# End of the expert stage: last weights and last product in halves, biases added where the sums leave PSUM, banks of the last sum emptied batch by batch

**Trace summary.** One profiled execution on the slowest core, in us unless ns is written; L12 is line 12 of the kernel. 1 busy time (PEld: TensorE's weight loads), 2 busy tenths in 40 slices (PEclk: granted clock), 3 DMA queues, 4 the chain that ended last, 5 costly groups with the idle time before them and its releaser, 6 DMA issues.

```text
span 592.8 us, 7735 instructions
## 1 busy us (share of the span) xinstructions
PE 478.7 (81%) x3000; PEld 369.5 (62%) x3000; DVE 286.1 (48%) x760; ACT 236.0 (40%) x359; POOL 135.3 (23%) x160
## 2 busy tenths in 40 slices
PE   1749989989979989979989996869686476676671
PEld 1749979979969979969979985754222121122261
DVE  0346486775866775766676786533101000100063
ACT  3266484584584584584484574202100000000100
POOL 7033215213204213204215213000220220220200
PEclk9969999989989989989999997858877897777876
DMA  6952020020020020020000076324999999999438
GB/s 215 287 216 78 1 80 0 1 80 1 1 79 1 2 79 0 1 80 0 1 2 1 1 319 270 129 80 193 408 402 423 400 406 420 401 412 394 162 109 250
DMA packets 22381, 94.62 MB, mean 160 GB/s; under 512 B 4047, under 2 KB 7696, under 8 KB 17226
## 3 DMA queue, kind: packets, MB, share of 16 engines
q1 hardware_dynamic: 19346, 91.12, 40.0%
q10 hardware_dynamic: 1208, 2.66, 1.4%
q0 software_dynamic: 1792, 0.36, 0.3%
HBM read 88.46 MB, written 5.27 MB: 158 GB/s over the span
## 4 chain that ended last, share of the span: by engine, by line
PE 57%; DMA 20%; ACT 11%; DVE 5%; SPq 3%; issue 2%; POOL 0%; ACTq 0%; DVEq 0%
DMA STAGE<-in_ew 18%; PE PS L446 16%; PE PS L483 11%; PE PS L496 8%; ACT XD L715 4%; PE PS L650 3%; PE PS L673 3%; PE PS L523 2%; PE PS L522 2%; ACT CV L746 2%; PE PS L541 2%; PE PS L515 2%; SPq L262 2%; DVE H L1178 2%; DMA X<-in_xp 1%
## 5 line engine op out<-in xcount | busy, mean ns | idle before, releaser
L446 PE MATMUL PS<-Wt,XD 128*122 128x192 f32 x576 | 98.5, 332 | 12.7 <-ACT XD L715 12.7
L446 PEld LDWEIGHTS PS<-Wt,XD 128*122 128x122 f32 x576 | 94.5, 188 | 13.9 <-issue 12.6
L673 PE MATMUL PS<-STAGE,HG 128*32 128x384 f32 x384 | 63.7, 664 | 31.7 <-DMA STAGE<-in_ew 30.6
L926 DVE SCALAR_TENSOR_TENSOR CV<-PS,CHAN,CV 128x857 f32<-128x857 f32 (+2 forms) x72 | 79.8, 1108 | 18.6 <-ACT CV L746 16.9
L405 POOL TENSOR_TENSOR AG<-AG,CV 128x732 f32<-128x732 f32 x24 | 50.9, 2121 | 159.8 <-ACT CV L757 159.8
L673 PEld LDWEIGHTS PS<-STAGE,HG 128*32 128x32 f32 x384 | 17.6, 143 | 74.1 <-DMA STAGE<-in_ew 44.6
L496 PE MATMUL PS<-Wf,AG 128*122 128x192 f32 (+1 forms) x336 | 61.4, 338 | 2.7 <-POOL AG L407 2.7
L283 POOL DMA_DIRECT2D YB<-YS x56 | 30.0, 544 | 135.7 <-ACT YS L859 135.7
L650 PE MATMUL PS<-STAGE,XPD 128*32 128x384 f32 x384 | 49.6, 597 | 13.8 <-DMA STAGE<-in_ew 12.6
L496 PEld LDWEIGHTS PS<-Wf,AG 128*122 128x122 f32 (+1 forms) x336 | 56.8, 194 | 2.8 <-POOL AG L407 2.8
L1137 DVE TENSOR_TENSOR HB<-PS,b1T 128x64 f32<-128x64 f32 x48 | 7.1, 218 | 78.5 <-PE PS L660 78.5
(11 more groups left out here) (124 smaller groups left out, 780.4 us busy)
## 6 DMA issues: line engine op xcount, KB each, us to landing
STAGE<-in_ew SPq DMA_DIRECT2D x64, 1152.0 KB, 22.3
X<-in_xp SPq DMA_DIRECT2D x8, 1134.0 KB, 5.1
out<-H SPq DMA_DIRECT2D x4, 504.0 KB
out<-H ACTq DMA_DIRECT2D x4, 504.0 KB
YB<-YS POOLq DMA_DIRECT2D x56, 6.0 KB, 5.2
H<-in_txt SPq DMA_DIRECT2D x1, 672.0 KB
Wt<-in_wt SPq DMA_DIRECT2D x1, 576.0 KB, 4.0
PB<-in_pos SPq DMA_DIRECT2D x1, 544.5 KB
```

Source lines behind the costliest of these rows:

```text
L446: mm = nc.tensor.matmul(bank(E_BANK[q])[0:ROWS, k * D:(k + 1) * D], XD[:, c, j, a:a + ROWS], Wt[:, c, r, :], start=(c + r == 0), stop=(c + ...
L673: mm = nc.tensor.matmul(bank(Y_BANK + g % 2)[TILE * p:TILE * p + TILE, 0:2 * D], HG[:, j, 2 * B * p:2 * B * p + TILE], w, start=(j == 0), ...
L926: nc.vector.scalar_tensor_tensor(out=cv[:, d:SEQ], in0=wide(U_BANK[c])[:, 0:SEQ - d], scalar=CHAN[:, c, k:k + 1], in1=cv[:, d:SEQ], op0=AL ...
```

**Timings so far.**

| before | |
|---|---|
| time, median of 3 runs | 594.27 us (593.7 to 595.35) |
| the profiled execution's own time | 594.86 us |
| its span | 592.8 us |
| TensorE busy, share of the span | 81% |
| VectorE busy | 48% |
| ScalarE busy | 40% |
| chain that ended last, DMA `STAGE<-in_ew` | 18% of the span |
| ScalarE's DMA queue, in all | 1208 packets, 2.66 MB, 1.4% of 16 engines' span |
| DMA engines busy, 500 to 530 us and 570 to 580 us | 1.01 and 0.71 |
| last weights landed, last `w2` product ended | 556.1 us, 561.6 us |
| first store issued, last `H` sum ended | 571.9 us, 583.1 us |

**Reference program.**

```python
xs = jnp.einsum('bmd,bmnp->bnpd', xn, d)                       # 8 x 64 expert inputs of 192
h = jax.nn.gelu(jnp.einsum('bnpd,ndh->bnph', xs, w1) + b1[None, :, None, :], approximate=False)
ys = jnp.einsum('bnph,nhd->bnpd', h, w2) + b2[None, :, None, :]
y = jnp.einsum('bnpd,bmnp->bmd', ys, c)                        # back to 858 tokens a batch
...
h = h + y
```

**Modification.**

`send` waits for one more step of `ys_ready` where it sends the second half of the last group. The last unit is loaded by two DMAs of half its rows each, and the last product runs in two passes, pairs 0 and 1 and then pairs 2 and 3; the second waits for the second half-load ahead of its middle. `keep_y` goes from ScalarE to VectorE, adds `b2` there, and for the last group works in two halves. `b2` comes from a new tile `B2` of 32 rows for each pair, filled by GpSimd's queue with 4 broadcasts a group, 32 in all, in place of two loads into `b2e`. The four VectorE additions of `b2` to `YB` are gone, and TensorE itself waits for all sends. In the last sum VectorE takes the 4 results of one batch, then those of the next; the banks are 0 to 3 for the even batch and 4 to 7 for the odd one.

```diff
-        b2e = here("b2e", [P, D])
+        B2 = here("B2", [P, 2 * D])
...
+        def load_w2_part(sp, s, e0, r):
+            sp.dma_start(STAGE[:, s, :].rearrange("p (e n) -> p e n", e=2)[:, :, r.start * D:r.stop * D],
+                         ew2[e0:e0 + 2, :, :].rearrange("e (p r) d -> p e (r d)", r=KJ)[:, :, r.start * D:r.stop * D]).then_inc(staged[s] if r.start == 0 else in_half, 16)
+
         def send(eng, g, sent, pairs=range(PAIRS)):
-            eng.wait_ge(ys_ready, g + 1)
+
+            eng.wait_ge(ys_ready, g + 1 + (g == NG - 1 and pairs.start >= PAIRS // 2))
...
-        LAST = [(b + k, 2 * q, min(2, TILES - 2 * q)) for b in range(0, B, 2) for q in range(4) for k in range(2)]
+        LAST = [(b, 2 * q, min(2, TILES - 2 * q)) for b in range(B) for q in range(4)]
...
-                for k in range(SLOTS, EXP):
+                for k in range(SLOTS, EXP - 1):
                     sp.wait_ge(w_spent, k - SLOTS + 1)
                     load_unit(sp, k)
-                    if k == EXP - PAIRS:
-                        sp.dma_start(b2e[0:EXP, :], eb2).then_inc(in_b2, 16)
-                        sp.dma_start(b2e[EXP:P, :], eb2).then_inc(in_b2, 16)
-
-                send(sp, NG - 1, last_sent, range(0, PAIRS // 2))
+
+                sp.wait_ge(w_spent, EXP - SLOTS)
+                load_w2_part(sp, (EXP - 1) % SLOTS, EXP - 2, range(0, KJ // 2))
+                load_w2_part(sp, (EXP - 1) % SLOTS, EXP - 2, range(KJ // 2, KJ))
+
+                send(sp, NG - 1, last_sent, range(0, 1))
+                send(sp, NG - 1, last_sent, range(2, 3))
...
-                for g in range(NG - 1):
-                    send(pool, g, ys_sent[g % 2])
+                pool.wait_ge(xt_done, B)
+                for g in range(NG):
+                    wait(pool, ys_ready, g)
+                    for p in range(PAIRS):
+                        n = g * GROUP + 2 * p
+                        pool.dma_start(B2[TILE * p:TILE * (p + 1), :], eb2[n:n + 2, :].rearrange("(o k) d -> o (k d)", o=1).broadcast_to([TILE, 2 * D])).then_inc(in_b2, 16)
+                    if g < NG - 1:
+                        send(pool, g, ys_sent[g % 2])
...
-                    for j in range(KJ):
-                        for p in range(PAIRS):
-                            if j == 0:
-                                pe.wait_ge(staged[(u + p) % SLOTS], ((u + p) // SLOTS + 1) * 16)
...
+                    for pairs in ((range(PAIRS),) if g < NG - 1 else (range(0, 2), range(2, PAIRS))):
+                        for j in range(KJ):
+                            if g == NG - 1 and pairs.stop == PAIRS and j == KJ // 2:
+                                pe.wait_ge(in_half, 16)
+                            for p in pairs:
+                                if j == 0:
+                                    pe.wait_ge(staged[(u + p) % SLOTS], ((u + p) // SLOTS + 1) * 16)
...
-                for i in range(0, len(LAST), 2):
-
-                    b, t0, count = LAST[i]
-                    pe.wait_ge(yb_ready, b // 2 + 1)
-                    wait(pe, o_ready, i + 2 - 8)
-                    for k in range(count):
-                        for h in range(2):
-                            rows = slice(h * EXP, h * EXP + EXP)
-                            mm = nc.tensor.matmul(bank((i + h) % 8)[:, k * D:(k + 1) * D], CTt[rows, b // 2, (t0 + k) * P:(t0 + k + 1) * P], YB[rows, b // 2, :],
...
+                all_sent(pe)
+                for j in range(B // 2):
+                    for q in range(4):
+
+                        _, t0, count = LAST[q]
+                        wait(pe, o_ready, (j - 1) * 8 + 4 + q + 1 if j > 0 else 0)
+                        for k in range(count):
+                            for h in range(2):
+                                rows = slice(h * EXP, h * EXP + EXP)
+                                mm = nc.tensor.matmul(bank(h * 4 + q)[:, k * D:(k + 1) * D], CTt[rows, j, (t0 + k) * P:(t0 + k + 1) * P], YB[rows, j, :],
+                                                      start=True, stop=True)
+                                if k == count - 1:
+                                    mm.then_inc(o_done[h], 1)
...
-                    keep_y(g)
                     gelu(g + 1)
...
-                keep_y(NG - 1)
-                send(act, NG - 1, last_sent, range(PAIRS // 2, PAIRS))
+                send(act, NG - 1, last_sent, range(1, 2))
+                send(act, NG - 1, last_sent, range(3, 4))
...
+                def keep_y(g, half=None):
+
+                    rows, pairs = (slice(0, P), PAIRS) if half is None else (slice(half * EXP, (half + 1) * EXP), PAIRS // 2 * (1 + half))
+                    dve.wait_ge(w_spent, spent(g, 1) - PAIRS + pairs)
+                    dve.wait_ge(in_b2, (g + 1) * PAIRS * 16)
+                    wait(dve, ys_sent[g % 2], g // 2 * GROUP * 16)
+                    nc.vector.tensor_tensor(YS[rows, g % 2, :], bank(Y_BANK + g % 2)[rows, 0:2 * D], B2[rows, :], ALU.add).then_inc(ys_ready, 1)
+
...
                 for g in range(1, NG):
                     if g + 1 < NG:
                         diagonal(g + 1)
+                    keep_y(g - 1)
                     bias(g)
                     if g + 1 < NG:
                         keep_h(g + 1)
 
-                dve.wait_ge(in_b2, 2 * 16)
-                all_sent(dve)
-                for i in range(B // 2):
-                    nc.vector.tensor_tensor(YB[:, i, :], YB[:, i, :], b2e[:, :], ALU.add).then_inc(yb_ready, 1)
+                keep_y(NG - 1, 0)
+                keep_y(NG - 1, 1)
                 for n, (b, t0, count) in enumerate(LAST):
-                    dve.wait_ge(o_done, n + 1)
+                    dve.wait_ge(o_done[b % 2], b // 2 * 4 + t0 // 2 + 1)
```

More of the change, by code:

```diff
@@ L235, in build @@
         ys_sent, last_sent = [sem("ys_sent0"), sem("ys_sent1")], sem("last_sent")
-        yb_ready, o_done, o_ready, stored = sem("yb_ready"), sem("o_done"), sem("o_ready"), sem("stored")
+        in_half, o_done, o_ready, stored = sem("in_half"), [sem("o_done0"), sem("o_done1")], sem("o_ready"), sem("stored")
         def wait(eng, s, n):
@@ L667, in second @@
                     u = BURSTS.index((g, 1)) * PAIRS
-                    for j in range(KJ):
-                        for p in range(PAIRS):
-                            if j == 0:
-                                pe.wait_ge(staged[(u + p) % SLOTS], ((u + p) // SLOTS + 1) * 16)
[L672 to L676, removed]
+                    for pairs in ((range(PAIRS),) if g < NG - 1 else (range(0, 2), range(2, PAIRS))):
[5 more added lines that the diff above has]
+                                    pe.wait_ge(staged[(u + p) % SLOTS], ((u + p) // SLOTS + 1) * 16)
+                                w = STAGE[:, (u + p) % SLOTS, :].rearrange("p (e n) -> p e n", e=2)[:, :, j * D:(j + 1) * D]
+                                mm = nc.tensor.matmul(bank(Y_BANK + g % 2)[TILE * p:TILE * p + TILE, 0:2 * D], HG[:, j, 2 * B * p:2 * B * p + TILE], w,
+                                                      start=(j == 0), stop=(j == KJ - 1), tile_position=(0, TILE * p))
+                                if j == KJ - 1:
+                                    mm.then_inc(w_spent, 1)
                 first(0)
@@ L687, in _ @@
                 second(NG - 1)
-                for i in range(0, len(LAST), 2):
-                    b, t0, count = LAST[i]
-                    pe.wait_ge(yb_ready, b // 2 + 1)
-                    wait(pe, o_ready, i + 2 - 8)
-                    for k in range(count):
-                        for h in range(2):
-                            rows = slice(h * EXP, h * EXP + EXP)
-                            mm = nc.tensor.matmul(bank((i + h) % 8)[:, k * D:(k + 1) * D], CTt[rows, b // 2, (t0 + k) * P:(t0 + k + 1) * P], YB[rows, b // 2, :],
-                                                  start=True, stop=True)
-                            if k == count - 1:
-                                mm.then_inc(o_done, 1)
+                all_sent(pe)
[10 more added lines that the diff above has]
+                                    mm.then_inc(o_done[h], 1)
             @block.scalar
@@ L854, in keep_h @@
                     nc.scalar.activation(HS[:, 0:HID], bank(H_BANK)[:, 0:HID], ACT.Identity).then_inc(hs_ready, 1)
[L856 to L859, removed]
                 def gelu(g):
```

**After the run.** The edit cost 0.58% of the run time.

The kernel after takes 597.58 us (median of 8 runs, 596.03 to 599.97) beside 594.77 us for the kernel before: the ratio is 1.0058, with a 95% interval of 1.0035 to 1.0082. It became slower. The profiled execution took 599.76 us, one of the longest of the eight (median 597.58), so its rows show the loss larger than the median has it.

What follows compares the result with a forecast made beforehand. The weight stream, all 16 DMA engines full at 409 GB/s, was taken to bound the kernel, with a serial tail behind it; broadcasts +3.0, product +0.9, sends -1.5, bias addition -0.5 gave about +2 us: 596.2 us, 80% range 592.4 to 598.6.

Steps and rivals of the forecast that it cites:

- The broadcasts delay the last weights by 3 us: Full weight stream: six groups of bias broadcasts (1.18 MB) ahead of the last weights, landing at about 559 instead of 556.1.
- The last product in two passes ends 1 us later and the half-load saves nothing: Last product: 24 steps replace 12, about 10 us from the GELU on, eating the early start; +0.9 us in the sum.
- some 6 or 7 at 0.64 us: Last product's 24 steps: this many at the lower clock, the others at 0.32 us, about 10 us from the GELU on.
- The prediction's sentence on the other side: Biases fit into gaps of the stream and the second pass runs at the higher clock throughout: only savings left, about 592.
- Sends and the bias addition save 2 us: Behind the last product: last sends shrink, about 1.5 us goes; bias addition of 0.37 us and its handover go, -0.5.
- two of the four issues of each queue would be out early: Last sends: they shrink from four to two issues a queue, part of the about 1.5 us saved.
- The order of the last sum changes about nothing: Last sum and stores: first store still waits for TensorE's third result, stores fill the DMA either way: about 0.

**Why the prediction was right in the sum and wrong in two of its terms.**

Forecast were 596.2 us and a range of 592.4 to 598.6; measured were 597.58 us beside 594.77, slower by the ratio 1.0058 (interval 1.0035 to 1.0082); of the chances, slower by over 0.3% had the largest, 0.48. The main cause of the loss is the bias broadcasts: 28 of the 32 put alone into the kernel before, with nobody reading them, took it from 595.08 to 601.3 us (ratio 1.0106, interval 1.0079 to 1.0134), and the complete change with the biases loaded only once, ahead of the full weight stream, took 589.06 us beside 595.08 (ratio 0.9909, interval 0.9884 to 0.9934).

- **The broadcasts delay the last weights by 3 us: the mechanism right, the size less than half.** The prediction took their 1.18 MB (less 0.10 MB that goes away) at the stream's 409 GB/s, 2.6 us, and raised it to 3. With the broadcasts alone the last weights landed 6.9 us late. The step that failed is the assumption that a byte of the broadcasts costs little more than a byte of the weights. The broadcasts' rows of 1536 B took some 3.9 us of all 16 engines in the profile of that run, and the weights moved more slowly beside them, about as much again; why they did stays open. With 32 different rows as the source of each transfer, in place of one row 32 times, the loss stayed (602.22 us beside 594.36, ratio 1.0134, interval 1.0102 to 1.0166), and with the broadcasts issued by ScalarE, through its hardware queue, the weights were 5.3 us late instead of 6.9. The page "DMA: Bandwidth & Descriptors" of the Trainium skill, section "Bandwidth", says that transfers under 64 KB are dominated by their descriptors; the trace agrees in the direction only: the transfers of 48 KB each delayed the weights by more than twice the 2.9 us of their bytes, but their own packets took 3.9 us, and the page has no figure for such transfers between large ones.
- **The last product in two passes ends 1 us later and the half-load saves nothing: wrong.** With the last load, the last product and its copy and sends in halves, and nothing else of the change, the kernel took 591.39 us beside 595.08 (ratio 0.9947, interval 0.9923 to 0.9970), and the product ended 2.65 us earlier. The step that failed is "some 6 or 7 at 0.64 us": twice the steps were counted, but with the first of them at the lower clock of the product before. TensorE was at 2.4 GHz at the end of the preceding product (its last rows of weight loads stand 0.32 us apart), kept it over the 1.13 us gap for the GELU, and with work in hand it never stopped: 6.7 us instead of the 10 that were counted. The kernel before lost pace, behind its stall of 2.38 us: granted clock 0.66 in the 5 us around the restart, 0.99 with the halves. By an estimate 1.4 us of the gain is pace: the 42 records behind the stop took 5.49 us, and 4.07 us where ScalarE issued the broadcasts and the higher clock stayed. The two passes also overlapped for three steps. What the half-load has of the gain wasn't tried; by its landing times it is at most about 1 us, an estimate. The prediction's sentence on the other side had the higher clock, but only for the second pass and only together with biases that cost nothing.
- **Sends and the bias addition save 2 us: right without the broadcasts, lost in the whole.** From the product's end to the start of the last sum it was 5.45 us before, 4.61 with the halves alone, 3.36 in the change with the biases loaded once, and 5.14 in the change as it is. The step that failed is the assumption that two of the four issues of each queue would be out early. The prediction did not see that GpSimd issues the last group's broadcasts behind eight sends of 4.34 us, so that the first half of the sum waits for its bias until the second is ready too (the last broadcast lands at 566.9, the product ends at 566.91, and both additions follow back to back).
- **The order of the last sum changes about nothing: right.** Alone it gave 594.2 us beside 595.08 (ratio 0.9994, interval 0.9972 to 1.0015); from the first store to the end of the span it is 20.5 to 22.3 us in all of these traces.

So the forecast was close by luck, because two errors went against each other: a loss of about 7 us in the weight stream that was put at 3, and a gain of about 2.7 us in the product that was put at a loss of 0.9. In the profiled executions the change sums up so: + 7.3 us until the last product starts (151.35 beside 144.07 us from the stage's start), - 2.5 in it and its stall (6.73 beside 9.22), - 0.3 in sends and bias, + 0.2 in the last sum and stores: + 4.7 us. The medians of all runs put the loss at 2.8 us.

**What to carry to other kernels.**

In a stretch where the DMA engines are full, a small load on another queue is not free and not priced by its bytes: here 1.18 MB cost more than twice what they would at the stream's rate. Load what is small ahead of the stream where there is room (tried here with the biases of one group only). A product that must wait for its last operand can gain by being split, even if each part uses half of the array's column strips: the work that can start keeps the engine going, and a stop can cost pace after it as well as its own length. And a part that is finished early gains only if all that its next step needs is early too, here a bias that was queued behind eight other transfers.

**What the hardware showed.**

- 24 transfers of 32 rows of 1536 B, 1.18 MB, held up the weights in a full stream of 409 GB/s by 6.9 us through GpSimd's queue and by 5.3 us through ScalarE's, where their bytes alone would be 2.9 us at the stream's rate.
- TensorE came back at half its pace (a row of loads every 0.64 us) after a stop of 2.38 us ahead of the last product in the kernel before, but at full pace (a row every 0.32 us) after one of 2.39 us ahead of an earlier product of the same execution (485.73, granted clock 1.00 from 485.5 to 490), after one of 1.77 us where ScalarE issued the broadcasts, and after the gap of 1.13 us ahead of the last product in two passes. So the length of the stop alone does not decide it; what does stays open.
- VectorE's addition out of PSUM took 0.56 us for 64 x 384 as for 128 x 384: splitting it by partitions doubles its time, and pays only where the first half runs early.
